# Attention and ternary MLP on one core: scores issued ahead of the last tile's transposes, and the next batch's first value tiles issued inside the end of this one

## What was changed

TensorE's order within a tile becomes: value tile `it + 3`, scores of `it`, transposes of `it - 1`, output of `it - 2`. The value tiles 0 to 2 of batch b + 1 are formed in the end of batch b, between the transposes of tile 7 and its output; those of batch 0 come before the loop. The output of tile 6 now stands ahead of the transposes of tile 7. The other engines follow: VectorE takes c's sum and the row maximum ahead of the scaling and the low half of the transposes; ScalarE takes c's high half first and scales the diagonal after the exponential; GpSimd does the taps of `it + 1` before the rest of `it - 1`, and the taps of the next batch's tile 0 at the end; the DMA queue issues the early shifts before the last stores and before the next input's load. The special places for c of tile 3 inside y are gone.

```diff
-def main_bank_order():
-    order = [("v", it) for it in range(LEAD)]
+def bank_order(last):
+    order = []
     for it in range(NT):
...
-    return order + [("av", NT - 2), ("av", NT - 1)]
+    order.append(("av", NT - 2))
+    if not last:
+        order += [("next", i) for i in range(LEAD)]
+    return order + [("av", NT - 1)]
...                                   # sync (DMA queue)
-                for i in range(LEAD):
-                    shifts(b, i)
...
+                else:
+                    for i in range(LEAD):
+                        shifts(b + 1, i, ("next", i), b, last)
+                    for i in range(LEAD):
+                        store(b, NT - 3 + i)
                     for i in range(4):
                         load_rows(b + 1, i)
...                                   # tensor
             def batch(b, last):
-                for i in range(LEAD):
-                    v_tile(b, i)
                 for it in range(NT):
                     if it % (NT // 2) == 0:
-                        y_half(b, it // (NT // 2))
+                        y_half(b, it // (NT // 2), last)
                     if it + LEAD < NT:
-                        v_tile(b, it + LEAD)
+                        v_tile(b, it + LEAD, ("v", it + LEAD), b, last)
+                    scores(b, it, last)
                     if it >= 1:
                         transposes(b, it - 1)
-                    scores(b, it)
                     if it >= 2:
-                        values(b, it - 2)
+                        values(b, it - 2, last)
+                values(b, NT - 2, last)
                 transposes(b, NT - 1)
-                values(b, NT - 2)
...
+                else:
+                    for i in range(LEAD):
+                        v_tile(b + 1, i, ("next", i), b, last)
+                values(b, NT - 1, last)
...                                   # scalar
+                    c_high(b, it)
                     if it >= 1:
                         probs_hi(b, it - 1)
-                        scale_diag(b, it - 1)
...
+                    if it >= 1:
+                        scale_diag(b, it - 1)
...
-                    if it != NT // 2 - 1:
-                        c_high(b, it)
...
                 else:
-                    for c in range(NXC):
+                    for c in range(2):
                         split_x(b + 1, c)
+                    probs_hi(b, NT - 1)
+                    for c in range(2, NXC):
+                        split_x(b + 1, c)
+                    scale_diag(b, NT - 1)
...                                   # gpsimd
-                taps_of(b, 0)
                 for it in range(NT):
                     if it >= 3:
                         inv_std(b, it - 3)
+                    if it + 1 < NT:
+                        taps_of(b, it + 1)
                     if it >= 1:
                         rest(b, it - 1)
-                    if it + 1 < NT:
-                        taps_of(b, it + 1)
...
+                if not last:
+                    taps_of(b + 1, 0)
...                                   # vector
                     if it + LEAD < NT:
-                        v_out(b, it + LEAD)
+                        v_out(b, it + LEAD, ("v", it + LEAD), b, last)
+                    c_add(b, it)
+                    row_max(b, it)
                     if it >= 1:
                         row_scales(b, it - 1)
                         probs_low(b, it - 1)
-                    row_max(b, it)
+                    c_low(b, it)
                     if it >= 3:
                         normalize(b, it - 3)
-                    if it != NT // 2 - 1:
-                        c_add(b, it)
                     if it >= 2:
-                        residual(b, it - 2)
-                    if it != NT // 2 - 1:
-                        c_low(b, it)
+                        residual(b, it - 2, last)
                 row_scales(b, NT - 1)
-                probs_low(b, NT - 1)
                 normalize(b, NT - 3)
...
+                else:
+                    for c in range(2):
+                        split_x(b + 1, c)
+                    residual(b, NT - 2, last)
+                    probs_low(b, NT - 1)
+                    for i in range(LEAD):
+                        if i < 2:
+                            split_x(b + 1, 2 + i)
+                        v_out(b + 1, i, ("next", i), b, last)
+                    residual(b, NT - 1, last)
                 normalize(b, NT - 2)
                 normalize(b, NT - 1)
```

More of the change, by code:

```diff
@@ L69, in main_bank_order, with main_use @@
             order.append(("av", it - 2))
-    return order + [("av", NT - 2), ("av", NT - 1)]
-MAIN_USE = {name: n for n, name in enumerate(main_bank_order())}
-MAIN_PER = len(MAIN_USE) // 2
+    order.append(("av", NT - 2))
+    if not last:
+        order += [("next", i) for i in range(LEAD)]
+    return order + [("av", NT - 1)]
+MAIN_USE = [{**{("first", i): i for i in range(LEAD)},
+             **{name: LEAD + n for n, name in enumerate(bank_order(last))}} for last in (False, True)]
+MAIN_PER = len(bank_order(False)) // 2
 TR_USE = {name: n for n, name in enumerate((i, g) for i in range(NT) for g in range(i // 4 + 1))}
 TR_PER = len(TR_USE) // 2
-def main_use(name):
-    return MAIN_USE[name] % 2, MAIN_USE[name] // 2
+def main_use(name, last):
+    n = MAIN_USE[last][name]
+    return n % 2, n // 2
 def tr_use(name):
@@ L302, in attention, with wait_full, wait_taken @@
         ROUND = 2 * KD * FF // SUMS
-        def wait_full(eng, b, name):
-            s, k = main_use(name)
+        def wait_full(eng, b, name, last):
+            s, k = main_use(name, last)
             eng.wait_ge(main_full[s], b * MAIN_PER + k + 1)
-        def wait_taken(eng, b, name):
-            s, k = main_use(name)
+        def wait_taken(eng, b, name, last):
+            s, k = main_use(name, last)
             eng.wait_ge(main_taken[s], b * MAIN_PER + k + 1 + FREE)
@@ L328, in shift, with shifts @@
                     sp.dma_start(dst[r + to:r + to + n, :], src[r + 1 - to:r + 1 - to + n, :]).then_inc(landed, 16)
-            def shifts(b, i):
-                wait_taken(sp, b, ("v", i))
+            def shifts(b, i, name, at, last):
+                wait_taken(sp, at, name, last)
                 shift(v[:, i % 4, :], v_prev[:, i % 4, :], 1, prev_landed[i % 4])
@@ L336, in shifts @@
                 sp.dma_start(v_prev[0:1, i % 4, :], above).then_inc(prev_landed[i % 4], 16)
-                if i >= 4:
+                if name[0] != "first" and (name[0] == "next" or i >= 4):
                     sp.wait_ge(rest_ready, b * NT + i - 3)
@@ L362, in batch @@
                     if it + LEAD < NT:
-                        shifts(b, it + LEAD)
+                        shifts(b, it + LEAD, ("v", it + LEAD), b, last)
                     if it >= 4:
@@ L377, in batch @@
                     load_w2(range(NWQ // 2))
-                store(b, NT - 3)
-                if last:
-                    wait_full(sp, b, ("av", NT - 1))
+                    store(b, NT - 3)
+                    wait_full(sp, b, ("av", NT - 1), last)
                     load_w2(range(NWQ // 2, NWQ))
-                store(b, NT - 2)
-                store(b, NT - 1)
-                if not last:
+                    store(b, NT - 2)
+                    store(b, NT - 1)
+                else:
[3 more added lines that the diff above has]
+                        store(b, NT - 3 + i)
                     for i in range(4):
@@ L434, in _ @@
             sp.wait_ge(consts_set, 3)
+            for i in range(LEAD):
+                shifts(0, i, ("first", i), 0, False)
             batches(sp, batch)
@@ L446, in product, with main_free, y_half @@
                 return mm
-            def main_free(b, name):
-                s, k = main_use(name)
+            def main_free(b, name, last):
+                s, k = main_use(name, last)
                 pe.wait_ge(main_taken[s], b * MAIN_PER + k + FREE)
                 return s
-            def y_half(b, h):
+            def y_half(b, h, last):
                 pe.wait_ge(g_ready, KD)
@@ L459, in y_half @@
                 for e in range(KD):
-                    s = main_free(b, ("y", h, e))
+                    s = main_free(b, ("y", h, e), last)
                     o = slice(e * P, (e + 1) * P)
@@ L463, in y_half, with v_tile @@
                         (g_hi, xT_hi), (g_hi, xT_lo), (g_lo, xT_hi))]).then_inc(main_full[s], 1)
-            def v_tile(b, it):
-                s = main_free(b, ("v", it))
+            def v_tile(b, it, name, at, last):
+                s = main_free(at, name, last)
                 pe.wait_ge(xT_ready, b * NXC + it * P // XC + 1)
@@ L482, in transposes, with scores @@
                     mm.then_inc(tr_full[s], 1)
-            def scores(b, it):
+            def scores(b, it, last):
                 if it % (NT // 2) == 0:
                     for e in (KD - 2, KD - 1):
```

(57 more changed lines are left out.)

## The program it belongs to

```python
B, S, D = 8, 1024, 512
q, k, v = split(x @ W_qkv + b_qkv)
A = softmax(causal(q @ k.T / sqrt(D)))
C = w0 * v_prev + w1 * v + w2 * v_next          # v shifted by one row down and up
out = A @ C - diag(A)[:, None] * (w2 * v_next)
x = layernorm(x + out)
h = gelu(x @ ternary(W1).T + b1)                # FF = 2048
x = layernorm(x + h @ ternary(W2).T + b2)
```

## Where the time went without the edit

| | before |
|---|---|
| median of three runs | 1846.95 us |
| span of the profiled execution | 1846.3 us |
| TensorE (PE) busy | 1787.0 us, 97% |
| VectorE (DVE) busy | 1159.4 us, 63% |
| ScalarE (ACT) busy | 488.2 us, 26% |
| GpSimd (POOL) busy | 595.4 us, 32% |
| mean granted TensorE clock | 0.992 of full speed |
| chain that ended last | PE 75%, DVE 16%, issue 3%, DMA 3% |

### Profiler output for the unedited kernel

The page is one execution under the profiler, slowest core; times in us unless marked ns, Lnnn a source line. Parts: engine busy times, 40 slices in busy tenths (PEclk is TensorE's granted clock), DMA queues, the critical chain, the costliest instruction groups (busy, mean ns, idle before and its releaser), DMA issues.

```text
span 1846.3 us, 23741 instructions
## 1 busy us (share of the span) xinstructions
PE 1787.0 (97%) x8258; PEld 1475.2 (80%) x8258; DVE 1159.4 (63%) x2127; ACT 488.2 (26%) x807; POOL 595.4 (32%) x583
## 2 busy tenths in 40 slices
PE   9999999999999999989999999999999999999998
PEld 6787877878787887877788888888888888888886
DVE  3786868687796868779965445544554445544554
ACT  2232323233232323345222221222122222222121
POOL 1546546364655636365121102111121102110220
PEclk9999999999999999999999999999999999999999
DMA  7224141423315242448100111011100110011101
GB/s 248 64 77 140 57 153 63 142 68 104 94 63 151 65 142 74 129 161 280 58 23 23 46 45 45 0 45 45 45 10 35 45 45 30 16 45 45 45 1 46
DMA packets 75134, 139.24 MB, mean 75 GB/s; under 512 B 11616, under 2 KB 13920, under 8 KB 74592
## 3 DMA queue, kind: packets, MB, share of 16 engines
q1 hardware_dynamic: 75104, 138.85, 22.8%
HBM read 71.71 MB, written 33.55 MB: 57 GB/s over the span
## 4 chain that ended last, share of the span: by engine, by line
PE 75%; DVE 16%; issue 3%; DMA 3%; POOL 1%; ACT 1%; SPq 1%; DVEq 0%; POOLq 0%
PE psum L445 24%; PE psum L961 24%; PE psum L975 24%; DVE c_sum L762 2%; DMA v_prev<-zero_row 2%; DVE c_sum L766 1%; PE psum L480 1%; PE psum L946 1%; DVE rows L791 1%; DVE neg_max L757 1%; DVE rows L779 1%; DVE c_lo L771 1%; PE psum L553 1%; DVE v L727 1%; DVE w2t L236 1%
## 5 line engine op out<-in xcount | busy, mean ns | idle before, releaser
L961 PE MATMUL psum<-x1T_hi,weights 128*128 128x512 f32 x1024 | 404.4, 395 | 0.9 <-issue 0.9
L975 PE MATMUL psum<-w2t,hid_hi 128*128 128x512 f32 x1024 | 399.7, 390 | 4.7 <-DVE hid_lo L1061 4.7
L975 PE MATMUL psum<-w2t,hid_lo 128*128 128x512 f32 x1024 | 399.6, 390 | 0.0
L961 PE MATMUL psum<-x1T_lo,weights 128*128 128x512 f32 x1024 | 399.0, 390 | 0.0
L1059 DVE CAST hid_hi<-hid 128x512 fp32r<-128x512 f32 x256 | 123.1, 481 | 365.2 <-ACT hid L1010 365.2
L1010 ACT ACTIVATE hid<-psum,b_col 128x512 f32<-128x512 f32 x256 | 176.7, 690 | 657.7 <-PE psum L961 653.1
L1028 POOL TENSOR_TENSOR stage<-stage,b_row 128x512 f32<-128x512 f32 x64 | 91.3, 1458 | 474.4 <-DVE x1T_lo L1054 474.4
L975 PEld LDWEIGHTS psum<-w2t,hid_hi 128*128 128x128 f32 x1024 | 192.7, 188 | 46.1 <-issue 5.5
L975 PEld LDWEIGHTS psum<-w2t,hid_lo 128*128 128x128 f32 x1024 | 192.8, 188 | 40.2
L961 PEld LDWEIGHTS psum<-x1T_hi,weights 128*128 128x128 f32 x1024 | 192.5, 188 | 39.6 <-issue 1.3
L961 PEld LDWEIGHTS psum<-x1T_lo,weights 128*128 128x128 f32 x1024 | 192.4, 188 | 38.4
(11 more groups left out here) (89 smaller groups left out, 2752.5 us busy)
## 6 DMA issues: line engine op xcount, KB each, us to landing
rows<-x_in SPq DMA_DIRECT2D x64, 256.0 KB, 2.9
x_scratch<-rows SPq DMA_DIRECT2D x64, 256.0 KB, 2.0
stage<-x_scratch SPq DMA_DIRECT2D x16, 1024.0 KB, 5.7
out<-stage SPq DMA_DIRECT2D x15, 1024.0 KB, 4.4
stage<-xT_in SPq DMA_DIRECT2D x7, 2048.0 KB, 10.1
v_prev<-v SPq DMA_DIRECT2D x64, 224.0 KB, 2.5
v_next<-v SPq DMA_DIRECT2D x64, 224.0 KB, 2.5
stage<-w1T_in SPq DMA_DIRECT2D x4, 1024.0 KB, 8.1
```

What stands on the lines that cost most here:

```text
L961: mm = pe.matmul(main_ps[f % 2], w1t[:, d, f * P:(f + 1) * P], part[:, u, d, :], start=(d == 0 and part is x1T_hi), stop=(d == KD - 1 and ...
L975: mm = pe.matmul(out_ps[t], part[:, f % 4, t * P:(t + 1) * P], w2t[:, f, :], start=(f == 0 and part is hid_hi), stop=(f == KF - 1 and part ...
```

## On the chip

The kernel needs nearly the same time, 0.5% more.

| | before | after |
|---|---|---|
| median of five runs | 1846.95 us | 1857.41 us |
| lowest and highest | 1846.49 to 1848.35 us | 1852.61 to 1861.17 us |
| ratio to before, 95% interval | | 1.005 [1.0034, 1.0067] |
| span of the profiled execution | 1846.3 us | 1859.4 us |
| TensorE busy, rest of the span | 1787.0, 59.3 us | 1792.8, 66.6 us |

The profiled execution of after is the longest of its five; its excess over the profile of before, 13.1 us, is 7.3 us of more idle TensorE and 5.8 us of more busy TensorE for the same 8258 matmuls. The clock in the table is that of the profiled executions; over the five runs of after it was 0.978 to 0.983.

The account below looks back on a forecast made before the run. The prediction took TensorE to bound the kernel: 1847 us, less 26 of waits removed and 5 of clock dips, plus 4 at batch boundaries, gave 1820 us, between 1809 and 1834.

Parts of the forecast that it names:

- What bounds the kernel: Attention: TensorE is busy 98.6 to 98.9 us of a 104 us batch period; its named waits total 39.7 us.
- The aimed waits: TensorE in attention: nearly all of 21.3 us for exponentials, and part of 13.3 us for value copies, would go.
- what is left of the rest: Attention's short tiles: 11 of the other 18.4 us of waits stay, plus about 3 us for exponentials; 26 us removed.
- the input's split: Batch's end: early value tiles wait for this VectorE work behind other instructions, 0.6 us at each of 7 boundaries, 4 us.
- The clock: Attention: a dip behind a wait costs 1.7 us in every second batch; with three of four gone, 5 us return.
- The way to the other side: Batch boundaries: tile 7's split and low halves 6 us late at each of 7, 42 against 31 gained, 1858 us; slower 0.03.

## Afterwards

### Why the prediction was wrong

The forecast was 1820 us with both halves of the change helping; the kernel took 1857.41 us against 1846.95 us. The main cause is one wait of TensorE in every batch, for a PSUM bank that VectorE frees too late (39.2 us in all): with the instruction that frees it moved up in VectorE's order, and nothing else, the kernel took 1832.13 us, 25 us less. The second is the last batch alone, 12 us. Either mended alone brings the time below that of the kernel before.

- **What bounds the kernel.** It was said that TensorE does, and that what could be won were its 39.7 us of waits in attention and the clock dips behind them. That was right as a bound, and it carried no guard against new waits.
- **The aimed waits.** Nearly all of 21.3 us for exponentials and part of 13.3 us for value copies were to go. All of both went: the trace after shows neither.
- **The step that failed: what is left of the rest.** 14 us of the 39.7 were kept, on the ground that VectorE's work per short tile is about as long as TensorE's. The named waits became 49.0 us. TensorE, no longer paused in small steps, ran through tiles 0 to 3 faster (at the third batch 32.3 us from y's first cast to the point below, 36.6 before), and VectorE gained only 1.0 us on the same stretch. They met at one point: the second product of y's second half (y is the scaled query side) needs the PSUM bank of tile 1's output, and the residual that frees it came last in VectorE's order for tile 3. That wait grew from 5.1 us in eight to 39.2 us in eight, and ate the gain: six batch periods together came out only 3.5 us shorter. With that residual put right behind the row maximum the kernel took 1832.13 us, and the wait fell to 4.2 us; 17.8 us of waits for y's low halves came up in its place. Part of the lateness is the change's own, and the prediction gave it no term: c of tile 3 (its convolved values), about 2.7 us of VectorE at the third batch, now stands ahead of this residual and stood behind it before. That share is read from the traces and was not run by itself.
- **The term that was missing.** The added cost at the batch boundaries was put on the input's split, 0.6 us at each, 4 us in all. No boundary shows a wait of TensorE. The cost came in the last batch alone, by way of the DMA queue: the batch's last stores now stand behind the shifts of three early value tiles in the queue, and tile 7's output behind these tiles on TensorE, so the stores, and behind them the first load of MLP weights, come later, the load by 8.4 us (779.05 against 770.70 us), while y of the last batch begins no later. ScalarE, which sums these weights between two casts of y, waited 10 us for it; TensorE stood for 7.8 us. The last batch period lost 9.8 us. With ScalarE's four sums moved behind the first exponential, and nothing else, the kernel took 1845.43 us, 0.21% below the kernel before in the same rounds, and the last batch period 106.1 us instead of 117.1. The Trainium skill, page TensorE: Matmul & The Clock Gate, section Architectural detail: the array is 16× 32×32, not 1× 128×128, says that ScalarE's queue is strictly first in, first out; the trace agrees, since the cast of y's third product, which needed only TensorE's result, started behind the sum, at 788.53 us.
- **The clock.** 5 us were to come back because waits would vanish. Instead the waits became one of 3.8 to 6.8 us in every batch, and each was followed by a stretch of TensorE at 1.2 GHz: 1.7 to 3.0 us lost behind each, 19 us in all, where before every second batch lost 1.7 us, 6.8 in all. The mean granted clock fell from 0.992 to 0.978. That this comes from the pauses and not from a denser TensorE is borne out by the kernel with the residual and the sums both moved: idle TensorE was 1820.9 - 1780.1 = 40.8 us, less than in either kernel, and the clock was 0.992 in that run and 0.986 to 0.989 in its three others, against 0.978 to 0.983 in the five runs of the kernel after.
- **The way to the other side.** It was named as the split and the low halves of tile 7 coming 6 us late at each boundary, 1858 us. The time is near by luck, the mechanism is not: nothing waited there.
- **What held.** The aimed waits went, and the gain was within reach. With both spots mended the same change took 1827.17 us (1822.72 to 1830.45), 1.2% below before. And the scores ahead do not pay without the early value tiles: with the value tiles back at the batch's beginning and the scores still ahead, the kernel took 1896.28 us.

Not settled: how much the late load costs once the residual is in place (5 us by medians, 9 by profiled spans); how much c of tile 3, back in its old places inside y, would give; what the early value tiles are worth with the old order of scores; and how much of the 1896.28 us belongs to the batch's end with no value tiles in it.

### What to carry to other kernels

When small waits of the bounding engine are removed, it does not gain their sum: it runs up to the next point at which it needs something from the helper that is still queued, here the release of a PSUM bank, so follow the helper's order up to that release before summing. When special places in an order are removed, ask what they kept out of the way. When one engine's queue is reordered, look at all that hangs on it, above all in a loop's last pass, where other work shares its queues (here a load, behind a store, that an in-order ScalarE waits on between two casts). Waits merged into one long pause can cost more than their sum: behind each of the eight pauses of 3.8 to 6.8 us the clock fell, behind those of 1.4 us and less in the kernel before it did not.

### What the runs showed of the hardware

- Pauses of the same length were followed by different clocks. In the kernels with tile 1's residual moved up, alone and together with ScalarE's sums, each of nine single waits of 2.48 to 2.53 us was followed by 0.57 to 0.62 of full speed over the next 4 us. Of six batches with a wait of 0.8 to 1.5 us and, 5 us later, one of 1.9 to 2.0, four kept 1.00 and two fell to 0.57. Here a single wait of 2.53 us and a pair of 0.97 and 1.95 us in the kernel with both moved, and then a pair of 0.98 and 1.99 us in the one with the residual alone:

```profile
277.80:281.80 4.00, 4.00 (x11) 3.13 (x12) 0.58 (x1) 0.00 (x0) 2.88 (x3) 0.57 0.39 131
...
483.20:487.20 4.00, 3.99 (x17) 3.30 (x18) 0.78 (x2) 0.69 (x1) 2.76 (x5) 1.00 0.31 102
```

```profile
277.00:281.00 4.00, 3.96 (x10) 3.12 (x11) 0.65 (x1) 0.00 (x0) 2.70 (x5) 0.57 0.31 101
```

In the kernel with the scores ahead but without the early value tiles, seven waits of 3.03 or 3.04 us at the batches' ends were followed by 1.00 twice and by 0.57 to 0.68 five times. So the length of a pause does not by itself say what follows it.

- The same addition on VectorE took 0.69 us with GpSimd idle, and 1.58 us when it began beside a GpSimd multiplication of two tensors that ran on for 1.0 us, both in the kernel after:

```profile
263.55 0.69 DVE L782 TENSOR_TENSOR c_sum<-c_sum,v_prev 128x512 f32<-128x512 f32 x1
...
273.43 1.58 DVE L782 TENSOR_TENSOR c_sum<-c_sum,v_prev 128x512 f32<-128x512 f32 x1
```

In the kernel after, VectorE's busy time in a 104 us stretch of attention fell from 79.6 to 75.4 us (358 to 462 us), and over the whole run from 1159.4 to 1130.3 us for the same 2127 instructions. That this is due to the taps' new places is likely and was not run by itself. The Trainium skill, page GPSIMD Engine Reference, section Specifications, says that GpSimd's SBUF interfaces are shared with VectorE and contended by instructions with two SBUF inputs; these rows agree.
